# Fill matmuls in three waits of TensorE, a later bias product and new queue orders in a two-layer attention kernel

**Profile.** One profiled execution on the slowest core, in us unless ns is written; L12 is line 12 of the kernel. 1 busy time (PEld: TensorE's weight loads), 2 busy tenths in 40 slices (PEclk: granted clock), 3 DMA queues, 4 the chain that ended last, 5 costly groups with the idle time before them and its releaser, 6 DMA issues.

```text
span 92.9 us, 1643 instructions; the slowest of 8 cores (87.4 to 92.9 us)
## 1 busy us (share of the span) xinstructions
PE 81.7 (88%) x597; PEld 58.1 (63%) x597; DVE 50.2 (54%) x134; ACT 39.5 (43%) x98; POOL 27.9 (30%) x63
## 2 busy tenths in 40 slices
PE   4957999977799999999587996979999999999980
PEld 1246969952498969672254855458747777697640
DVE  1021063686586547310998489894991609664250
ACT  2311003033668860881385837659436042470210
POOL 6972011232242041978995000500000050001020
PEclk9995555799999999999999999999999999999999
DMA  0999999200011000000000000000000000000011
GB/s 9 228 241 304 255 292 336 88 0 0 9 12 14 6 4 0 4 4 0 0 0 0 7 0 0 7 0 0 0 0 7 0 0 0 0 0 0 7 54 59
DMA packets 3767, 4.52 MB, mean 49 GB/s; under 512 B 1746, under 2 KB 2607, under 8 KB 3759
## 3 DMA queue, kind: packets, MB, share of 16 engines
q1 hardware_dynamic: 3471, 4.33, 16.6%
q10 hardware_dynamic: 288, 0.09, 0.4%
HBM read 4.07 MB, written 0.26 MB: 47 GB/s over the span
## 4 chain that ended last, share of the span: by engine, by line
PE 75%; DVE 8%; ACT 6%; DMA 6%; issue 2%; ACTq 0%
PE PS L821 10%; DMA cols<-in_cols 6%; PE PS L781 6%; PE PS L944 6%; PE PS L931 6%; PE PS L1048 5%; PE PS L835 4%; PE PS L773 4%; ACT probs L718 4%; DVE neg_max L549 4%; PE PS L970 3%; PE PS L1026 3%; PE PS L1035 3%; PE PS L1067 2%; PE PS L1080 2%; PE PS L893 2%
## 5 line engine op out<-in xcount | busy, mean ns | idle before, releaser
L366 POOL TENSOR_TENSOR rstd<-ve,half_neg 128x2 f32<-128x2 f32 (+1 forms) x12 | 7.9, 662 | 48.2 <-DVE ve L628 35.8
L549 DVE TENSOR_REDUCE neg_max<-PS 128x1 f32<-128x1024 f32 (+1 forms) x8 | 9.7, 1219 | 5.5 <-PE PS L931 5.4
L718 ACT ACTIVATE probs<-PS,neg_max 128x1024 f32<-128x1024 f32 (+1 forms) x8 | 8.9, 1112 | 4.3 <-DVE neg_max L549 4.3
L482 DVE BATCH_NORM_STATS2 stats<-PS 128x6 f32<-128x256 f32 x16 | 6.1, 422 | 8.4 <-PE PS L821 6.3
L773 PE MATMUL PS<-warm 128*128 128x512 bf16 x28 | 9.2, 444 | 1.2 <-DVE warm L477 1.2
L944 PE MATMUL PS<-score_rhs,probs 128*128 128x128 f32 (+1 forms) x64 | 8.3, 272 | 2.2 <-ACT probs L718 2.2
L821 PE MATMUL PS<-score_rhs,xT 128*128 128x206 f32 x32 | 9.6, 471 | 0.5 <-ACT score_rhs L658 0.5
L944 PEld LDWEIGHTS PS<-score_rhs,probs 128*128 128x128 f32 (+1 forms) x64 | 6.6, 140 | 4.3 <-ACT probs L718 2.8
L821 PEld LDWEIGHTS PS<-score_rhs,xT 128*128 128x128 f32 x32 | 8.7, 282 | 1.0 <-issue 0.8
L781 PE MATMUL PS<-nT,w_qkv 128*128 128x256 f32 (+1 forms) x24 | 6.8, 380 | 0.0
L565 DVE COPY probsT<-PS 128x512 f32<-128x512 f32 (+1 forms) x8 | 5.2, 650 | 2.6 <-PE PS L944 2.4
(11 more groups left out here) (133 smaller groups left out, 147.7 us busy)
## 6 DMA issues: line engine op xcount, KB each, us to landing
xT<-in_xT SPq DMA_DIRECT2D x4, 256.0 KB, 5.2
w_qkv<-in_w_qkv SPq DMA_DIRECT2D x1, 896.0 KB, 8.9
w_o<-in_w_o SPq DMA_DIRECT2D x1, 512.0 KB, 10.1
w_out<-in_w_out SPq DMA_DIRECT2D x1, 512.0 KB, 10.5
w<-in_w SPq DMA_DIRECT2D x1, 256.0 KB, 3.8
rows<-in_rows SPq DMA_DIRECT2D x1, 256.0 KB, 9.3
out<-res SPq DMA_DIRECT2D x2, 128.0 KB, 1.7
v_b<-in_v_b SPq DMA_DIRECT2D x1, 128.0 KB, 9.1
```

What stands on the lines that cost most here:

```text
L366: return pool.tensor_tensor(dst, src, half_neg[:, 0:n], ALU.pow)
L549: dve.tensor_reduce(neg_max[0:m, t:t + 1], PS[0:m, s_banks(t), :].rearrange("p b k -> p (b k)"), X_AXIS, ALU.max, negate=True).then_inc(s_ ...
L718: act.activation(probs[0:m, t % 4, :], PS[0:m, s_banks(t), :].rearrange("p b k -> p (b k)"), ACT.Exp, bias=neg_max[0:m, t:t + 1], accum_ou ...
```

**Old kernel.**

| | us |
|---|---|
| time, median of three runs | 94.42 |
| the profiled execution's own time | 94.59 |
| its span, on the slowest core (core 0) | 92.9 |
| spans of the eight cores | 92.9, 89.4, 87.6, 87.4, 87.6, 87.8, 87.5, 88.7 |
| TensorE busy on core 0 | 81.7 (88%) |
| VectorE busy | 50.2 (54%) |
| ScalarE busy | 39.5 (43%) |

**Task.**

```python
SCALE = D ** -0.5   # D = 256; x (2, 1024, 256), ctx (2, 77, 256)

def layer0_cross(q_in, ctx, W, b):
    q = q_in @ W.T + b
    return softmax(q @ ctx.T) @ ctx

def layer0_ffn(x, ...):               # 4 segments of 256 rows, 8 heads of 32
    xn = layernorm(x) * norm_w + norm_b
    # segment e uses the first D / 2**e columns of xn and of q_w, k_w, v_w
    q, k, v = xn_m @ q_w_m.T + q_b, xn_m @ k_w_m.T + k_b, xn_m @ v_w_m.T + v_b
    a = softmax(q @ k.T * SCALE) @ v      # per head, over all 1024 rows
    return x + pad(a_m @ o_w_m.T + o_b_m)

def layer1_cross(ctx, query, mask, Wv, Wk, Wq, Wo, bo):   # 16 heads of 16
    v, k, q = ctx_h @ Wv.T, ctx_h @ Wk.T, query_h @ Wq.T
    energy = where(mask == 0, -1e20, q @ k.T)
    return softmax(energy * SCALE) @ v @ Wo.T + bo

def layer1_ffn(x, weight, disha):
    return x @ weight.T + x.reshape(..., 4, 64).sum(-2) @ disha

x = x + layer0_cross(layernorm(x), ctx, W, b)
x = x + layer0_ffn(layernorm(x), ...)
x = x + layer1_cross(ctx, layernorm(x), mask, ...)
x = x + layer1_ffn(layernorm(x), weight, disha)
```

**Modification.** It adds a ninth matmul to the warm-up; puts two fills between the score matrix and the first scores; splits the score bias product ("sb") from the score matrix ("sw") and puts it behind the first scores, for TensorE and VectorE both; moves the products of the small weights ("mix") and the keys and values of the context ("kv") relative to the scores; takes the two fills in front of the first transposes of probabilities out and puts two more, in tasks of one, around the second ones; puts a fill behind the first pair scores of the loop and one behind the third, which wait for what read their bank last; and reorders tasks in the lists of TensorE, VectorE and ScalarE.

```diff
--- before.py
+++ after.py
@@ -38,7 +38,7 @@
 SCALE1 = D ** -0.5
 MASKED = -1e20
 RANKS = 64
-WARM_UP = 8
+WARM_UP = 9
 HR = P // DH0
 
 
@@ -120,33 +120,34 @@
 PT_AT = XW + P
 NORM_W = [D, D, D, D, D >> 1, D >> 2, D >> 2, D >> 3]
 
-ORDER_PE = [("sw", 0), ("sc", 0), ("mix", 0), ("fill", 1), ("sc", 1), ("sc", 2), ("kv", 0), ("fill", 2), ("pt", 0),
-            ("x1", 0), ("fill", 4), ("fill", 1), ("pt", 1), ("x1", 1), ("nt", 0), ("sc", 3), ("pt", 2), ("kp", 0),
-            ("nt", 1), ("qp", 0), ("x1", 2), ("kp", 1), ("pt", 3), ("vp", 0), ("x1", 3), ("qp", 1), ("nt", 2),
-            ("vp", 1), ("nt", 3), ("kp", 2), ("kp", 3)]
-ORDER_DVE = [("sw", 0), ("st0", 0), ("mix", 0), ("as", 0), ("st0", 1), ("pn", 0), ("st0", 2), ("as", 1), ("st1", 0),
-             ("pn", 1), ("as", 2), ("no", 0), ("st1", 1), ("pn", 2), ("no", 1), ("st0", 3), ("as", 3), ("pn", 3),
-             ("st1", 2), ("no", 2), ("vo", 0), ("st1", 3), ("no", 3), ("vo", 1)]
-ORDER_ACT = [("sw", 0), ("ex", 0), ("pt", 0), ("ex", 1), ("kv", 0), ("pt", 1), ("no", 0), ("ex", 2), ("nt", 0),
-             ("no", 1), ("pt", 2), ("kh", 0), ("nt", 1), ("ex", 3), ("qh", 0), ("pt", 3), ("kh", 1), ("no", 2),
-             ("nt", 2), ("no", 3), ("qh", 1), ("nt", 3), ("kh", 2), ("kh", 3)]
+ORDER_PE = [("sw", 0), ("fill", 2), ("sc", 0), ("sb", 0), ("sc", 1), ("mix", 0), ("kv", 0), ("sc", 2), ("pt", 0),
+            ("x1", 0), ("fill", 4), ("fill", 1), ("fill", 1), ("pt", 1), ("fill", 1), ("x1", 1), ("nt", 0),
+            ("sc", 3), ("pt", 2), ("kp", 0), ("nt", 1), ("qp", 0), ("x1", 2), ("kp", 1), ("pt", 3), ("vp", 0),
+            ("x1", 3), ("qp", 1), ("nt", 2), ("vp", 1), ("nt", 3), ("kp", 2), ("kp", 3)]
+ORDER_DVE = [("sw", 0), ("st0", 0), ("sb", 0), ("mix", 0), ("as", 0), ("st0", 1), ("pn", 0), ("st0", 2), ("as", 1),
+             ("st1", 0), ("pn", 1), ("no", 0), ("as", 2), ("st1", 1), ("pn", 2), ("no", 1), ("st0", 3), ("as", 3),
+             ("pn", 3), ("st1", 2), ("no", 2), ("vo", 0), ("st1", 3), ("no", 3), ("vo", 1)]
+ORDER_ACT = [("sw", 0), ("ex", 0), ("pt", 0), ("ex", 1), ("pt", 1), ("kv", 0), ("no", 0), ("ex", 2), ("nt", 0),
+             ("no", 1), ("pt", 2), ("nt", 1), ("kh", 0), ("ex", 3), ("kh", 1), ("pt", 3), ("qh", 0), ("no", 2),
+             ("qh", 1), ("nt", 2), ("no", 3), ("nt", 3), ("kh", 2), ("kh", 3)]
 
 
 ORDER_POOL = [("r0", 0), ("r0", 1), ("r0", 2), ("r1", 0), ("r1", 1), ("r0", 3), ("r1", 2), ("r1", 3)]
-LOOP_PE = [("vp", 2), ("sc", 0), ("vp", 3), ("tu", 0), ("sc", 1), ("tu", 1), ("rr", 0), ("pv", 0), ("tu", 2),
-           ("sc", 2), ("rr", 1), ("tu", 3), ("op", 0), ("tu", 4), ("pv", 1), ("sc", 3), ("rr", 2), ("tu", 5),
-           ("zT", 0), ("pv", 2), ("tu", 6), ("e", 0, 0), ("tu", 7), ("rr", 3), ("e", 0, 1), ("op", 1), ("pv", 3),
-           ("tt", 0, 0), ("oz", 1), ("wf", 1), ("tp", 0, 0), ("zT", 1), ("tt", 0, 1), ("e", 1, 0), ("tp", 0, 1),
-           ("e", 1, 1), ("fill", 2), ("fill", 1), ("tt", 1, 0), ("wo", 0), ("tt", 1, 1), ("tp", 1, 0), ("tp", 1, 1),
-           ("fill", 1), ("uT", 0), ("fill", 2), ("wo", 1), ("ff", 0), ("uT", 1), ("fill", 2), ("ff", 1)]
-LOOP_DVE = [("mx", 0), ("mx", 1), ("vo", 2), ("vo", 3), ("rc", 0), ("tu", 0), ("mx", 2), ("tu", 1), ("mx", 3),
-            ("tu", 2), ("at", 0), ("rc", 1), ("mx", 4), ("tu", 3), ("mx", 5), ("op", 0), ("at", 1), ("rc", 2),
+LOOP_PE = [("sc", 0), ("fill", 1), ("vp", 2), ("vp", 3), ("tu", 0), ("sc", 1), ("tu", 1), ("rr", 0), ("pv", 0),
+           ("tu", 2), ("sc", 2), ("fill", 1), ("tu", 3), ("rr", 1), ("op", 0), ("pv", 1), ("tu", 4), ("sc", 3),
+           ("rr", 2), ("tu", 5), ("zT", 0), ("pv", 2), ("tu", 6), ("e", 0, 0), ("tu", 7), ("rr", 3), ("e", 0, 1),
+           ("op", 1), ("pv", 3), ("tt", 0, 0), ("oz", 1), ("wf", 1), ("tp", 0, 0), ("zT", 1), ("tt", 0, 1),
+           ("e", 1, 0), ("tp", 0, 1), ("fill", 1), ("e", 1, 1), ("tt", 1, 0), ("wo", 0), ("tt", 1, 1), ("tp", 1, 0),
+           ("tp", 1, 1), ("fill", 1), ("uT", 0), ("wo", 1), ("ff", 0), ("uT", 1), ("fill", 2), ("ff", 1),
+           ("fill", 1), ("fill", 1)]
+LOOP_DVE = [("mx", 0), ("mx", 1), ("vo", 2), ("rc", 0), ("tu", 0), ("vo", 3), ("mx", 2), ("tu", 1), ("mx", 3),
+            ("rc", 1), ("at", 0), ("tu", 2), ("mx", 4), ("tu", 3), ("mx", 5), ("op", 0), ("rc", 2), ("at", 1),
             ("tu", 4), ("mx", 6), ("tu", 5), ("mx", 7), ("tu", 6), ("rc", 3), ("at", 2), ("e", 0, 0), ("tu", 7),
             ("e", 0, 1), ("at", 3), ("op", 1), ("e", 1, 0), ("n1", 0), ("e", 1, 1), ("wo", 0), ("wf", 0), ("n1", 1),
             ("wo", 1), ("ff", 0), ("ff", 1)]
-LOOP_ACT = [("ex", 0), ("ex", 1), ("tu", 0), ("tu", 1), ("rr", 0), ("ex", 2), ("ex", 3), ("tu", 2), ("rr", 1),
-            ("tu", 3), ("ex", 4), ("ex", 5), ("tu", 4), ("tu", 5), ("rr", 2), ("ex", 6), ("zT", 0), ("ex", 7),
-            ("tu", 6), ("tu", 7), ("rr", 3), ("e", 0, 0), ("e", 0, 1), ("tt", 0, 0), ("zT", 1), ("tt", 0, 1),
+LOOP_ACT = [("ex", 0), ("ex", 1), ("tu", 0), ("tu", 1), ("rr", 0), ("ex", 2), ("ex", 3), ("tu", 2), ("tu", 3),
+            ("rr", 1), ("ex", 4), ("ex", 5), ("tu", 4), ("tu", 5), ("rr", 2), ("zT", 0), ("ex", 6), ("ex", 7),
+            ("tu", 6), ("rr", 3), ("tu", 7), ("e", 0, 0), ("tt", 0, 0), ("e", 0, 1), ("zT", 1), ("tt", 0, 1),
             ("e", 1, 0), ("wo", 0), ("e", 1, 1), ("tt", 1, 0), ("tt", 1, 1), ("wo", 1), ("uT", 0), ("uT", 1)]
 
 
@@ -490,6 +491,7 @@
 
                     dve.wait_ge(ld_w0, 16)
                     dve.tensor_reduce(w0_neg[:, :], w0[:, :, :], X_AXIS, ALU.add, negate=True).then_inc(wn_done, 1)
+                elif name == "sb":
                     dve.wait_ge(sb_ps, 1)
                     dve.tensor_copy(score_b[:, :], PS[:, SB_BANK, 0:NK]).then_inc(sb_sb, 1)
                 elif name == "st0":
@@ -794,12 +796,6 @@
                         for ch in range(C):
                             pe.matmul(PS[:, SW_BANK, cq * NK:(cq + 1) * NK], w0[:, ch, cq * P:(cq + 1) * P], ctxT[:, ch, :],
                                       start=(cq == 0 and ch == 0), stop=False, skip_group_check=True)
-                    pe.wait_ge(ld_cols, 16)
-                    for ch in range(C):
-                        mm = pe.matmul(PS[:, SB_BANK, 0:NK], b0[:, ch:ch + 1].to_broadcast([P, P]), ctxT[:, ch, :], start=(ch == 0),
-                                       stop=(ch == C - 1))
-                    mm.then_inc(sb_ps, 1)
-
                     pe.wait_ge(wn_done, 1)
                     pe.wait_ge(part_ready, 1)
                     for ch in range(C):
@@ -808,6 +804,13 @@
                                        ctx_part[:, ch, :].unsqueeze(1).to_broadcast([P, C, NK]),
                                        start=False, stop=(ch == C - 1), skip_group_check=True)
                     mm.then_inc(sw_ps, 1)
+                elif name == "sb":
+                    pe.wait_ge(ld_cols, 16)
+                    pe.wait_ge(ld_ctxT, 16)
+                    for ch in range(C):
+                        mm = pe.matmul(PS[:, SB_BANK, 0:NK], b0[:, ch:ch + 1].to_broadcast([P, P]), ctxT[:, ch, :], start=(ch == 0),
+                                       stop=(ch == C - 1))
+                    mm.then_inc(sb_ps, 1)
                 elif name == "sc":
                     pe.wait_ge(ld_xT[i], 16)
                     if i == 0:
@@ -1089,7 +1092,7 @@
                     keep_warm(i, X_BANKS[2] + 1 if ("sc", 2) in ORDER_PE[n:] else KEY_BANK[0])
                 else:
                     stage(name, i)
-            for kind, n, *c in LOOP_PE:
+            for at, (kind, n, *c) in enumerate(LOOP_PE):
                 if kind == "sc":
                     pair_scores(n)
                 elif kind == "tu":
@@ -1101,7 +1104,16 @@
                 elif kind == "vp":
                     stage(kind, n)
                 elif kind == "fill":
-                    keep_warm(n, FILL_BANK)
+                    turned_so_far = sum(task[0] == "tu" for task in LOOP_PE[:at])
+                    if ("oz", 1) in LOOP_PE[:at]:
+                        keep_warm(n, FILL_BANK)
+                    else:
+
+                        if turned_so_far:
+                            pe.wait_ge(pt_second, turned_so_far)
+                        else:
+                            pe.wait_ge(k_sb, C * ITEMS)
+                        keep_warm(n, KEY_BANK[0])
                 else:
                     post(kind, n, *c)
```

**Effect.** The edit saved 4.9% of the run time.

The changed kernel takes 89.97 us (median of four runs, 89.73 to 90.07), the kernel before 94.56 us beside it (94.33 to 94.80). The ratio is 0.951, with a 95% interval of 0.948 to 0.955: 4.6 us or 4.9% faster. The profiled execution took 89.88 us at a longest span of 88.2 us.

A forecast was written before the change was run, and what follows sets the result against it. The prediction took TensorE's clock on one core as the bound where the change acts first; 87.6 + 1.7 = 89.3 us without such a core, plus 0.1 small terms, plus 0.9 remaining excess, gave 90.3 us, range 88.6 to 93.4 us.

The forecast's parts named there:

- the size, and that it lies in the clock of the head: Head, before the first scores: core 0 was expected to keep its clock there, minus 5.3 us.
- the wait for the bias columns: Before the score bias product: core 0 waits 0.84 us, its clock then stands at 0.50; the change takes the columns off the path.
- which loss is the common one: Head of core 0: clock at 0.50 after the columns' wait, first scores 3.09 us against core 2's 1.64 us.
- half of core 1's excess: Core 1, head at full speed, took 89.4 us; about half its 1.8 us excess stays on some core, plus 0.9 us.
- The small terms: Head and loop: bias product minus 0.4, ninth fill plus 0.3, later probabilities plus 0.5, reordered queues minus 0.3; together plus 0.1 us.
- the probabilities that come later: Head: VectorE takes the mix matmuls before assembling the first scores, so the first probabilities come later, plus 0.5 us.
- from the first to the fourth pair of scores in the loop: Loop, around the 1.50 us wait for the first probabilities, which is cut in two: reordered queues there, minus 0.3 us.
- the ninth fill and the moved bias product: Head: bias product leaves the path of the scores, minus 0.4 us; ninth warm-up fill, plus 0.3 us.
- The feared new waits: Before keys and values and first transposes, no fill: some core drops to 0.50 every run, loses 5.3 us; 94.7 us or slightly more.

**Why the prediction was right on the time, and which step failed.**

The main cause of the measured gain: in the kernel before, TensorE on some core loses its full clock of 2.4 GHz in the head or never gets it there. Three cores that traces caught, one in the kernel before and two in the same kernel with a warm-up of six matmuls for eight, were at 1.2 GHz until 16.8 to 17.6 us and took 92.5 to 93.1 us. Spans of 92.6 to 92.9 us happened to 16 of 120 cores of the kernel before, in 11 of 15 executions, and each of those eleven took 94.3 to 94.6 us. In 32 core spans of the changed kernel it happened to none, and the longest was 88.3 us. Where no core of the kernel before lost time, it took 89.68 us; the changed kernel's fastest execution took 89.73 us. The gain is thus made of the lost clock; work and path together are as long as before. The three fills of the head alone, added to the kernel before, brought 94.40 us to 90.58 us, and no core of 32 took 90 us or more.

- **Right: the size, and that it lies in the clock of the head.** The prediction read 5.3 us from the profile of before as the difference of the slowest core (92.9 us) and an undisturbed one (87.6 us), whose first scores took 3.09 and 1.64 us. It forecast 90.3 us; 89.97 us was measured. The undisturbed level held: 87.6 us before, 87.6 us after (medians of such cores in the two profiled executions).
- **Wrong: that the wait for the bias columns is what must go for the head to be safe.** In the profiled core that wait of 0.84 us stood just in front of the fall, so it was taken for the cause. Another core of the same execution (core 7) waited there for 0.52 us and kept its clock. With the bias product moved out of the way but the three head fills left out the kernel took 91.96 us, with cores of 89.5 to 91.1 us in three executions of four. With the product back in front of the scores and every fill kept it took 90.10 us, and none of 40 cores took more than 90.0 us; the wait itself did not show in that kernel's trace, so this does not acquit it. It is with the fills that slow cores stayed away (spans of 89.0 us or more: none of 32 in the changed kernel, one of 40 with the product in front, three of 32 without the fills). The ninth of the warm-up and the two in front of the first scores were not tried apart. Moving the bias product helps too where nothing else is done: alone it brought 94.40 us to 91.55 us, and none of 32 cores took 91.8 us or more. Either measure is enough against the worst cores. Whether the wait made core 0 fall is open.
- **Wrong: which loss is the common one.** The profile showed a core that had the full clock and fell. The commoner form, 15 of the 16 slowest cores of before as their spans and mean clocks tell it, is a core that never had it in the head. With the warm-up cut to six matmuls 20 of 32 cores lost time, and the trace showed two of 92.5 and 93.1 us whose first full clock was at 16.8 and 17.4 us, neither of them with a wait for the columns. A single profiled execution picks one of the forms by chance, and that the time came out right although the trace showed the rarer one is luck in part: both forms cost about 5.3 us.
- **Wrong: that half of core 1's excess would stay.** Core 1 took 89.4 us with its first scores at full speed, and the prediction added 0.9 us, half of its 1.8 us, as what stays on some core. Its loss lies behind the head, where its clock was at 0.50 from about 20.4 to 23.8 us. Such falls were the other two places of the change: at the waits around the first probabilities, and at the wait of 1.50 us in the loop. In the kernel before 20 of 120 cores had a mean clock under 0.985. With only the head fills added the kernel took 90.58 us, with four such cores in 32; with the changed head and the old loop three in 24; with the new loop and the new fills around the first probabilities none in 104 (the changed kernel and two variants of it with another head). So the excess of the slowest core over the undisturbed level of 87.6 us was not 0.9 but 0.4 to 0.7 us, and it is no fall. It is how late a core first reaches full speed: in the profiled execution the first scores start between 6.59 and 7.96 us, no core waits for the context, and from there all eight take 80.0 to 80.2 us.
- **Nearly right: the small terms.** They were forecast to add up to plus 0.1 us; the undisturbed level did not move (87.6 us before and after), so they came to about nothing. Held between an undisturbed core of before (core 2) and core 0 of after, from the first scores to the first attention product it takes 7.83 us instead of 7.21 us (plus 0.6; plus 0.5 was forecast for the probabilities that come later), and from the first to the fourth pair of scores in the loop 16.61 instead of 17.01 us (minus 0.4; minus 0.3 was forecast). For the ninth fill and the moved bias product minus 0.1 was forecast; the first scores start at 7.53 instead of 7.80 us (minus 0.3; medians of eight cores and of the seven of before that kept their clock), though they differ by up to 1.4 us among cores.
- **The feared new waits stayed harmless.** The prediction's way to the other side was a fall in new waits without a fill, in front of the keys and values of the context and of the first transposes. The first is there, 0.52 us on every core of the profiled execution, and none of the 104 cores just counted has a mean clock that shows a fall. The second did not come about: no core waits there.

The Trainium skill says on its page "TensorE: Matmul & The Clock Gate", in "What's actually happening" (Part 1), that the gate watches on a schedule that does not restart with the kernel, so that the point of warm-up varies from run to run. This case's traces agree that it varies: the same head came to full speed between about 3.9 and 6.7 us on the eight cores of before, an estimate from where the rows turn from the slow to the quick duration. The same section of the Trainium skill says that "the ramp penalty is <1% of a typical kernel span"; here a core that was not at full speed until about 17 us lost about 5.3 us on 87.6 us, or 6%, and the measurement decides.

The changed kernel is less exposed, not immune. With the same head and the old loop one core took 90.3 us at a mean clock of 1.000 in 24, and with the bias product in front of the scores one of 40 took 90.0 us: it had not yet reached full speed when it had to wait 0.34 us for the context. Four executions with no such core cannot exclude one in a larger number. Why the low clock of the head lasts to 17 us although TensorE is busy nearly throughout was not tried.

**What to carry to other kernels.**

When a program's cores have the same work and the slowest is some per cent behind at a lower clock, compare cores and executions before instructions: the fastest execution tells what the program is worth, and the share of cores that lose the clock tells what can be won by fills. Place fills where TensorE really waits (three of them in the head were worth 2 us here, in four executions of each kernel), and reach with the warm-up to the landing of the first input, since a fill where a core does not wait is paid (four in front of the bias product made cores without a loss 0.9 us slower). Don't take the wait in front of a fall in one trace for the cause of all falls; put it back alone, see in the trace that it came back, and count.

**What the runs showed of the hardware.**

- In the head, once low, the clock stayed low through full work. Core 0 of the kernel before was busy for 9.76 of the 10.24 us in which it stood at 0.50, and came back at 17.6 us only. With a warm-up of six matmuls core 0 was at half speed until 17.4 us; two stretches of it, with TensorE busy for all of them (PE busy first):

```profile
12.00:14.00 2.00, 2.00 (x8) 1.29 (x7) 1.18 (x6) 0.00 (x0) 0.00 (x0) 1.00 0.90 159
14.00:16.00 2.00, 2.00 (x7) 1.88 (x7) 1.18 (x4) 0.23 (x1) 0.73 (x1) 1.00 0.67 133
```

- The same rows show a clock of 1.00 for work at half speed: ahead of a core's first record the view has nothing else to show. The durations tell it (16 score matmuls in 4.50 us against 2.96 us on an undisturbed core), the clock does not.
- The length of a wait does not tell whether the clock is lost. In one execution with the bias product in front of the scores two cores waited for the context for 0.33 and 0.34 us: the one whose warm-up had already sped up (3.53 us for nine matmuls) did its next eight products in 1.12 us, the one whose warm-up had not (4.02 us) in 1.99 us. With a warm-up of six matmuls, slow on both cores (2.74 us), the products behind a wait of 1.08 us took 1.12 us and those behind 1.24 us took 1.99 us.
- Losses have forms of their own. A core that gets no full clock in the head, or loses it there, loses about 5.3 us (92.9 against 87.6 us; with a warm-up of six 93.1 against 86.5 us). One that comes to it late loses less: with a warm-up of six, cores whose first scores took 2.62 and 3.08 us and whose next work was quick took 89.1 and 90.2 us, where the quickest took 86.5 us. A fall at the first probabilities (core 1 of before, 89.4 us) or in the loop (core 7 of before, 88.7 us) costs about 1.4 us each, counted from the start of the first scores: 81.2 us to the end against 79.7 to 79.9 us on the undisturbed cores.
